# Heads' cross-attention: eight of a block's 20 tiles of exponentials masked in memory by VectorE and GpSimd instead of by a product

### What is the reference?

```python
def _L0_xattn_ref(Q, K, V, mask, W_Q, W_K, W_V, W_O):
    q = _split_heads(Q @ W_Q.T)              # 16 heads of 8
    k = _split_heads(K @ W_K.T)
    v = _split_heads(V @ W_V.T)
    scores = jnp.einsum('bhqd,bhkd->bhqk', q, k) / jnp.sqrt(jnp.float32(DK))
    scores = jnp.where(mask == 0, -jnp.inf, scores)
    weights = jnp.nan_to_num(jax.nn.softmax(scores, axis=-1), nan=0.0)
    attn = jnp.einsum('bhqk,bhkd->bhqd', weights, v)
    return attn.transpose(0, 2, 1, 3).reshape(Q.shape[0], Q.shape[1], D) @ W_O.T
```

### What does the change do?

For the parts 0 to 3 and the first half of the queries (`b == 0`), that is for 8 of the 20 tiles of a pass, the mask product is left out. Their exponentials are masked in place afterwards: capped at 2^100 and multiplied by 1 or 0. VectorE does tiles 4, 6, 12 and 14 in one operation each, placed behind maxima 6, 8, 14 and 15 (`BEHIND`); GpSimd does tiles 0, 2, 8 and 10 in two operations each. The values' products wait for both. In the preparation of a block ScalarE writes the first half of these four parts' masks as 1 + mask / 2^100.

```diff
--- before.py
+++ after.py
@@ -823,6 +823,7 @@
         v_x = sb("x_v_x", [P, KTX, GH, V])
         zero = sb("x_zero", [P, 512], BF16)
         pad = sb("x_pad", [P, NX * KTX])
+        one = sb("x_one", [P, 1])
         top = sb("x_top", [P, GH * T])
         top_rest = sb("x_top_rest", [P, GH * T])
         top_parts = sb("x_top_parts", [P, 3, GH * T], BF16)
@@ -846,10 +847,17 @@
         part_in = [sem(f"x_part_in{kt}") for kt in range(KTX)]
         top_split, top_ps, top_sb, top_in = sem("x_top_split"), sem("x_top_ps"), sem("x_top_sb"), sem("x_top_in")
         top_reset, split_s = sem("x_top_reset"), sem("x_split")
+        hidden, hidden_pool, finite = sem("x_hidden"), sem("x_hidden_pool"), sem("x_finite")
         x_ps, exp_done, pv_done = sem("x_x_ps"), sem("x_exp_done"), sem("x_pv_done")
         o_copied, o_ps, o_norm = sem("x_o_copied"), sem("x_o_ps"), sem("x_o_norm")
         oT_ps, oT_sb, y_ps, y_done = sem("x_oT_ps"), sem("x_oT_sb"), sem("x_y_ps"), sem("x_y_done")
         block = ctx.enter_context(nc.Block())
+
+
+
+        HIDE_DVE, HIDE_POOL = (1, 3), (0, 2)
+        HIDE = HIDE_DVE + HIDE_POOL
+        HALF = S // 2
 
 
         EXP0, PV0, M0, ONE = 3, KTX, NM + 1, 1
@@ -999,6 +1007,7 @@
             nc.gpsimd.memset(stage_k[:, :, :, ROWS:ROWS + 3], -1.0)
             nc.gpsimd.memset(stage_k[:, :, :, ROWS + 4:AUG], 0.0)
             nc.gpsimd.memset(zero[:], 0.0)
+            nc.gpsimd.memset(one[:], 1.0)
             nc.gpsimd.memset(v_aug[:, :, :, E:V], 1.0).then_inc(padded, 1)
             pool.wait_ge(padded, 2)
 
@@ -1011,6 +1020,23 @@
             for b in range(2):
                 pool.wait_ge(q_rest2, b + 1)
                 nc.gpsimd.tensor_copy(q_rows(2, b), q_thrice(q_rest[:, b])).then_inc(q_lo, 1)
+            _, count = block_range(pool)
+            with pool.Fori(0, count * G) as s:
+                for i, kt in enumerate(HIDE_POOL):
+                    for j in range(GH):
+                        n = 4 * kt + 2 * j
+                        there, done, small = s * 48 + 48, s * NT_X + (EXP0 + n + 1), s * 2 * len(HIDE_POOL) + (2 * i + j + 1)
+                        for value in (there, done, small):
+                            pool.compute_val(value)
+                        pool.wait_ge(padded, 3)
+                        pool.wait_ge(exp_done, done)
+                        nc.gpsimd.tensor_scalar(probs[:, n % 8, :], probs[:, n % 8, :], BIG, None, ALU.min).then_inc(finite, 1)
+                        pool.wait_ge(padded, 3)
+                        pool.wait_ge(part_in[kt], there)
+                        pool.wait_ge(padded, 3)
+                        pool.wait_ge(finite, small)
+                        nc.gpsimd.tensor_tensor(probs[:, n % 8, :], probs[:, n % 8, :], bias_T[:, kt, 0:HALF],
+                                                ALU.mult).then_inc(hidden_pool, 1)
 
         @block.scalar
         def _(act):
@@ -1044,8 +1070,15 @@
                     there = i * KTX + (kt + 1 + ONE)
                     act.compute_val(there)
                     act.wait_ge(bT_ps, there)
-                    nc.scalar.copy(bias_T[:, kt, :], bank[:, MASK_BANK[kt], :].bitcast(BF16)).then_inc(bT_sb, 1)
-
+                    turned_mask = bank[:, MASK_BANK[kt], :].bitcast(BF16)
+                    if kt in HIDE:
+                        nc.scalar.activation(bias_T[:, kt, 0:HALF], turned_mask[:, 0:HALF], ACT.Identity, scale=1.0 / BIG,
+                                             bias=one[:])
+                        nc.scalar.copy(bias_T[:, kt, HALF:S], turned_mask[:, HALF:S]).then_inc(bT_sb, 1)
+                    else:
+                        nc.scalar.copy(bias_T[:, kt, :], turned_mask).then_inc(bT_sb, 1)
+
+                act.wait_ge(padded, 3)
                 take_mask(0)
                 act.wait_ge(rest1_ok, this)
                 nc.scalar.copy(k_rows(1, GH, H), thrice(rest, H - GH)).then_inc(mid_ok, 1)
@@ -1196,6 +1229,21 @@
                 dve.wait_ge(top_ps, turned)
                 nc.vector.tensor_copy(top_rows[:], bank[0:3 * GH * T, 4, 0:P // 2].bitcast(BF16)).then_inc(top_sb, 1)
 
+            def hide(s, n):
+
+                kt = n // 4
+                there, done = s * 48 + 48, s * NT_X + (EXP0 + n + 1)
+                for value in (there, done):
+                    dve.compute_val(value)
+                dve.wait_ge(part_in[kt], there)
+                dve.wait_ge(padded, 3)
+                dve.wait_ge(exp_done, done)
+                nc.vector.scalar_tensor_tensor(out=probs[:, n % 8, :], in0=probs[:, n % 8, :], scalar=BIG,
+                                               in1=bias_T[:, kt, 0:HALF], op0=ALU.min, op1=ALU.mult).then_inc(hidden, 1)
+
+
+            BEHIND = {6: 4, 8: 6, 14: 12, 15: 14}
+
             dve.wait_ge(m_done, count * NM + M0)
             rows_of_maxima(tail, 1)
             for g in range(G - 1):
@@ -1210,6 +1258,8 @@
                             dve.compute_val(there)
                             dve.wait_ge(bias_in[n // 4], there)
                         maximum(n, (s + count) * NM + (n + 1))
+                        if n in BEHIND:
+                            hide(s, BEHIND[n])
 
                     found, turned = (s + count) * NM + (NM + M0), s + 2
                     for value in (found, turned):
@@ -1218,6 +1268,9 @@
                     dve.wait_ge(top_in, 16 * (g + 1))
                     rows_of_maxima(Chain(dve, split_s, s * 4), turned)
             normalise(G - 2)
+            with dve.Fori(count * (G - 1), count * G) as s:
+                for n in BEHIND.values():
+                    hide(s, n)
             normalise(G - 1)
             for t in range(T):
                 dve.wait_ge(y_ps, t + 1)
@@ -1367,10 +1420,14 @@
                             pe.compute_val(used)
                             pe.wait_ge(exp_done, used)
                             out = bank[:, 1 + n % 3, :]
-                            nc.tensor.matmul(out, keys_x[:AUG, kt, j, :], q_aug[:AUG, GH * g + j, b * 512:(b + 1) * 512],
-                                             start=True, stop=False)
-                            nc.tensor.matmul(out, net.ident_b[:], bias_T[:, kt, b * 512:(b + 1) * 512],
-                                             start=False, stop=True).then_inc(x_ps, 1)
+                            later = b == 0 and kt in HIDE
+                            ins = nc.tensor.matmul(out, keys_x[:AUG, kt, j, :],
+                                                   q_aug[:AUG, GH * g + j, b * 512:(b + 1) * 512],
+                                                   start=True, stop=later)
+                            if not later:
+                                ins = nc.tensor.matmul(out, net.ident_b[:], bias_T[:, kt, b * 512:(b + 1) * 512],
+                                                       start=False, stop=True)
+                            ins.then_inc(x_ps, 1)
                             if g < G - 1 and n < NM:
                                 if n == 0:
                                     there, taken = s * 16 + 16, s + 1
@@ -1386,6 +1443,16 @@
 
                             done = s * NT_X + (EXP0 + 4 * kt + 4)
                             pe.compute_val(done)
+                            if kt in HIDE_DVE:
+                                masked = s * 2 * len(HIDE_DVE) + 2 * (HIDE_DVE.index(kt) + 1)
+                                pe.compute_val(masked)
+                                pe.wait_ge(padded, 3)
+                                pe.wait_ge(hidden, masked)
+                            if kt in HIDE_POOL:
+                                masked = s * 2 * len(HIDE_POOL) + 2 * (HIDE_POOL.index(kt) + 1)
+                                pe.compute_val(masked)
+                                pe.wait_ge(padded, 3)
+                                pe.wait_ge(hidden_pool, masked)
                             pe.wait_ge(exp_done, done)
                             for c in range(4):
                                 j, b = c // 2, c % 2

```

### What does the profiler show before the change?

The page is one execution under the profiler, slowest core; times in us unless marked ns, Lnnn a source line. Parts: engine busy times, 40 slices in busy tenths (PEclk is TensorE's granted clock), DMA queues, the critical chain, the costliest instruction groups (busy, mean ns, idle before and its releaser), DMA issues. The chain is left out here.

```text
span 1116.7 us, 20252 instructions
## 1 busy us (share of the span) xinstructions
PE 909.7 (81%) x6277; PEld 497.4 (45%) x6277; DVE 682.8 (61%) x1924; ACT 563.5 (50%) x983; POOL 253.2 (23%) x275
## 2 busy tenths in 40 slices
PE   5568899964678999999999994386689999999972
PEld 2444344333452332333232224136257777777861
DVE  8677788225666676677677506544355766666652
ACT  2656566742575555555555664241034654555541
POOL 9959985022000000000000001001001222222231
PEclk8868999975888999999999998679699999999995
DMA  3776653225567555655655320000100000000000
GB/s 113 170 150 180 196 163 100 75 91 192 182 218 195 157 147 139 163 149 146 166 147 143 105 57 20 6 23 10 38 1 1 1 3 4 3 2 3 4 3 5
DMA packets 90988, 102.46 MB, mean 92 GB/s; under 512 B 35736, under 2 KB 60252, under 8 KB 90396
## 3 DMA queue, kind: packets, MB, share of 16 engines
q1 hardware_dynamic: 90104, 101.26, 32.0%
q10 hardware_dynamic: 804, 0.20, 0.1%
HBM read 90.27 MB, written 10.96 MB: 91 GB/s over the span
## 5 line engine op out<-in xcount | busy, mean ns | idle before, releaser
L1121 DVE CUSTOM_DVE_ANT_0 bank<-bank,x_bias,x_top 128x640 f32<-128x640 f32 x256 | 212.1, 889 | 64.0 <-PE bank L1268 63.5
L1082 ACT ACTIVATE x_work<-bank 128x512 f32<-128x512 f32 x320 | 182.6, 600 | 122.9 <-PE bank L1372 115.3
L724 POOL TENSOR_SCALAR r_zero<-r_raw 128x1024 bf16<-128x1024 int32 (+1 forms) x56 | 139.9, 2517 | 20.4 <-DMA r_raw<-in_mask_Bx1xSxS_ik 15.3
L1370 PE MATMUL bank<-x_q_aug,x_keys_x 96*128 96x512 bf16 x320 | 123.6, 386 | 7.8 <-DMA x_q_aug<-x_top_rows 4.5
L1372 PE MATMUL bank<-x_bias_T,ident_b 128*128 128x512 bf16 x320 | 123.2, 385 | 0.0
L409 ACT ACTIVATE a_work<-bank 128x512 f32<-128x512 f32 (+3 forms) x192 | 85.3, 495 | 51.6 <-PE bank L651 40.9
L2199 PE MATMUL bank<-Z,d_probs_T 128*128 128x128 f32 x816 | 109.2, 276 | 2.1 <-DVE d_probs_T L2176 1.1
L1266 PE MATMUL bank<-x_keys_m,x_q_aug 96*128 x256 | 102.1, 401 | 6.5 <-DVE x_top L1121 3.0
L2295 PE MATMUL bank<-ZT,d_y_T 128*128 128x512 f32 (+1 forms) x208 | 101.7, 602 | 0.7 <-ACT d_y_T L1967 0.7
L2199 PEld LDWEIGHTS bank<-Z,d_probs_T 128*128 128x128 f32 x816 | 99.3, 192 | 4.1 <-DVE d_probs_T L2176 2.3
L2164 DVE CUSTOM_DVE_ANT_0 d_scores<-bank,d_zero 128x512 f32<-128x512 f32 (+1 forms) x104 | 69.2, 670 | 48.9 <-PE bank L2295 48.6
(11 more groups left out here) (378 smaller groups left out, 1499.5 us busy)
## 6 DMA issues: line engine op xcount, KB each, us to landing
r_raw<-in_mask_Bx1xSxS_ik SPq DMA_DIRECT2D x48, 512.0 KB, 3.8
x_bias_T<-scr_bias SPq DMA_DIRECT2D x80, 256.0 KB, 2.6
x_bias<-scr_mask SPq DMA_DIRECT2D x56, 320.0 KB, 3.2
x_raw<-in_mask_Bx1xSxS_ik SPq DMA_DIRECT2D x3, 2560.0 KB, 11.1
x_keys_x<-scr_k SPq DMA_DIRECT2D x80, 48.0 KB, 2.1
scr_k<-x_k_kept SPq DMA_DIRECT2D x14, 240.0 KB, 2.3
x_keys_m<-scr_k SPq DMA_DIRECT2D x14, 240.0 KB, 2.7
Z<-in_ctx SPq DMA_DIRECT2D x5, 640.0 KB
```

The lines of the kernel that those rows point to most:

```text
L724: nc.gpsimd.tensor_scalar(self.zero[:, slot, 0:b - a], self.raw[:, n % 3, 0:b - a], 0.0, None, ALU.is_equal).then_inc(self.marked, 1)
L1082: nc.scalar.activation(probs[:, n % 8, :], bank[:, 1 + n % 3, :], ACT.Exp).then_inc(exp_done, 1)
L1121: nc.vector.tensor_tensor_reduce(out=m_bank(n), in0=m_bank(n), in1=bias[:, qt, :], scale=1.0, scalar=top[:, at:at + 1], op0=ALU.add, op1=A ...
L1370: nc.tensor.matmul(out, keys_x[:AUG, kt, j, :], q_aug[:AUG, GH * g + j, b * 512:(b + 1) * 512], start=True, stop=False)
```

### What were the times without the change?

| what | value |
|---|---|
| median of 3 runs | 1117.92 us (1114.81 to 1118.64) |
| profiled execution | 1118.48 us, span 1116.7 us |
| busy: TensorE (PE) / VectorE (DVE) | 909.7 us (81%) / 682.8 us (61%) |
| busy: ScalarE (ACT) / GpSimd (POOL) | 563.5 us (50%) / 253.2 us (23%) |
| first and last mask product (L1372) | start at 342.3 and 664.6 us |
| granted TensorE clock, 420 to 620 us | 1.00 of full speed |
| 460 to 500 us, busy PE / DVE / ACT / POOL | 38.86 / 28.17 / 22.60 / 0.00 us of 40 |

### What happened to the run time?

The kernel now needs 3.1% more time.

The changed kernel took 1152.04 us (median of 4 runs, 1149.9 to 1153.73) against 1117.64 us before (median of 4 runs here): ratio 1.031, 95% interval 1.028 to 1.034. It is slower by 34 us. The profiled execution's span is 1148.1 us (1116.7 before).

What follows compares the result with a forecast made beforehand. VectorE was taken to pace the 14 long passes, about +20 us; in the last two TensorE saves up to 3.4 us, of which GpSimd takes back 1 to 2. Forecast 1137 us, range 1120 to 1160.

Steps and rivals of the forecast that it cites:

- VectorE paces the long passes; TensorE's 27 us are mostly not on the path: In 14 long passes VectorE's back-to-back maxima set the pace; TensorE saves at most 1.7 us a pass, mostly without effect.
- Four masks a pass make a long pass 1.3 to 1.5 us longer, 20 us over 14: VectorE's four added operations, 3.0 us a pass, less what gaps and spare time absorb, lengthen each of 14 long passes.
- three masks among the maxima: In a long pass, three of VectorE's masked tiles ahead of its last maximum add 2.2 us.
- VectorE's two gaps: Two 0.83 us gaps between VectorE's maxima in a long pass absorb added work: -0.8 us and -0.2 us.
- the mask behind the last maximum: VectorE's mask after maximum 15, ahead of the split TensorE's next turn awaits, adds 0.3 us beyond the spare.
- the start of the pass: A shorter start of the next long pass gives back 0.2 us.
- The fused operation: VectorE's masking of one tile takes 0.75 us, as the nearest operation with the same shape and two tensors does.
- An estimate of 2 us for both operations of GpSimd on a tile; it takes 1 to 2 us back of 3.4 that the last two passes save: In the last two passes GpSimd's pair takes 4 us, ready barely before its product with the values, reducing TensorE's saving.
- The saving: In the last two passes, which have no maxima, TensorE's dropped mask products count: up to -3.4 us.
- The added work fits into VectorE's gaps and TensorE sets the pass: 1100 us: Rival: masks fit VectorE's gaps; TensorE saves 1.0 us in each of 14 passes, 1.7 in two; faster given 0.13.
- Contention between the two engines would only add: VectorE and GpSimd interfering with each other could only lengthen the kernel; no size was given.

### Why the direction was right and the size 15 us short

The kernel became slower by 34 us (1117.6 to 1152.0 us; forecast 1137) for two separate reasons. In the last two passes over the keys, which compute no maxima, GpSimd's masking holds back TensorE: 14.2 us. In the 14 long passes, which do, VectorE got more work than TensorE's saving gave back, and GpSimd adds a smaller part: 10.4 us in twelve of them and 4.9 in the first two. With VectorE's four tiles a pass alone masked in memory (the other tiles keeping their mask product) these twelve rose by 5.9 us and the last two passes fell by 0.4; with GpSimd's four alone the twelve rose by 2.6 and the last two by 12.6.

**"VectorE paces the long passes; TensorE's 27 us are mostly not on the path."** Right. With the eight mask products left out and no masking at all, twelve long passes shrank by 6.5 us only, from 253.4 to 246.9, and the kernel took 1113.0 us (one execution).

**"Four masks a pass make a long pass 1.3 to 1.5 us longer, 20 us over 14."** Right in kind, too high in sum: the 14 long passes rose by 15.3 us. It came out for the second pass of a pair: from one turn of the maxima to the next it went from 19.70 to 21.07 us, +1.37. Term by term: three masks among the maxima were put at +2.2 us and took 0.98 + 0.70 + 0.60 = 2.28; VectorE's two gaps were to give back 1.0 and gave 0.57 (0.83 twice before, 0.48 and 0.61 after); the mask behind the last maximum was put at +0.3 and cost nothing (1.62 us to the turn against 1.70), as TensorE had come 0.65 us late before and the mask adds 0.60; the start of the pass gave 0.24. In the first pass of a pair the handover between pairs shrank too, so that twelve long passes rose by 0.87 us each on average. The close agreement in the second pass is partly luck. The fused operation, forecast at 0.75 us, lasted 0.69 us alone and took 0.60 from start to next start, and with VectorE's masks alone a second pass took 20.67 us, with GpSimd's alone 20.11: 0.97 and 0.41 of a rise of 1.37. So 0.4 us of the rise is GpSimd's, which the forecast named only in passing and did not put into this sum. With GpSimd's work cut to one operation a tile, beside VectorE's masks as in the change, a second pass gained 0.31 us of that and stood at 20.76 us.

**"An estimate of 2 us for both operations of GpSimd on a tile; it takes 1 to 2 us back of 3.4 that the last two passes save."** This is the step that failed. By it the last two passes would have gained about 2 us, and they lost 14.2: 16 us too low, more than the whole miss of 15 us, since the long passes came out 4 to 5 us under their 20. The two operations took 2.90 us from the first tile's start to the second's, and a pair 5.7 to 6.0 us. In the passes without maxima a part of the keys had taken 2.9 us, so the product due after two parts waited 3.67 us. Four waits for GpSimd sum to 11.0 us, and in the 6 us behind each of the two long ones the granted clock was 0.56 and 0.69, where it had been 1.00. Leaving out GpSimd's first operation, the cap at 2^100, alone took the last pair from 44.4 to 28.9 us; giving GpSimd's tiles of the last pair to VectorE, which has no maxima there, took it to 28.9 us as well and the kernel to 1135.2 us, about what had been forecast. The only row behind the estimate was one product on a 128x128 tile, of 0.46 us, and it gave the first operation too little: the cap alone started 1.66 us ahead of the multiplication. The saving was over-rated too: even without any masking the last pair gained 1.3 us instead of 3.4, as TensorE there also waits for ScalarE's exponentials. The two errors, 16 us one way and 4 to 5 the other, partly cancel, and that is luck too.

**"The added work fits into VectorE's gaps and TensorE sets the pass: 1100 us."** Ruled out, since a kernel without any masking took 1113.0 us.

**"Contention between the two engines would only add."** Both operations do stretch where they meet, but in the long passes of the change it cost little. A fused operation that began at 550.54 us beside GpSimd's multiplication (549.89 to 551.05) lasted 1.05 us against 0.69 alone; the next maximum but one, at 552.94 us, waited 0.48 us for TensorE, whose products had waited for GpSimd until 551.15, so that the longer operation only used up a part of VectorE's wait. In the last two passes it counted more: there the cap of GpSimd's second tile lasted 1.81 us, beside VectorE's masks, instead of 1.48, and the long waits were 3.67 us against 3.35 with GpSimd's masks alone. The Trainium skill, "SBUF — State Buffer", section "Who interferes with whom", says that a VectorE operation with two inputs in SBUF contends with a GpSimd operation that reads SBUF; this trace agrees. By the same section an operation with at most one SBUF input, outside the two-port modes, does not; the maxima, which read their scores from PSUM and the mask from SBUF, kept their 0.89 us beside GpSimd's work, so the trace agrees there too.

For the size of GpSimd's work the Trainium skill, "GPSIMD Engine Reference", section 3.1, has 4497 ns for a two-input addition of 2048 elements, from which one estimates 1.12 us for 512. The traces show 1.13 us between the starts of two multiplications in a row, in the kernel without the cap, and 1.24 us from a multiplication to the next tile's cap in the change.

Left open: of the 4.9 us of the first pair, a wait of 1.96 us before part 0's products of its second pass follows a table load of ScalarE that delays GpSimd's first tile; with VectorE's masks alone the first pair lost 2.8 us; the rest was not traced to a cause. How much of the last pair's 14.2 us is the clock and how much the waits was not tried separately. An estimate: 11.0 us of waits, less the 1.3 us that the missing products save, leave about 4.5 us, which is what 6 us at 0.56 and 6 us at 0.69 lose if TensorE had been busy with needed work throughout.

### What carries over to other kernels?

Ask for each stage of a loop by itself what the new helper engine must deliver and by when: an operation that hides behind 14 long passes can stall the two short ones, and here those two cost 14.2 us, twelve of the long ones 10.4. Before an operation moves to an engine, find a row of that engine with the same shape and the same number of operations; an estimate from one operation on a tile a quarter as large gave 2 us where 2.9 were measured. Take the saved operation away without a replacement first: here that ceiling was 4.6 us of 1118 (one execution), less than what either engine's masking cost.

### What did the hardware show that had not been expected?

In the last two passes of the change two waits of 3.67 us were each followed by 6 us at a mean granted clock of 0.56 and 0.69, in which some matmuls of 512 columns took 0.63 us instead of 0.38: these stalls cost TensorE more than their own length. That is not so after every stall of this kind. With GpSimd's masks alone there were two waits of 3.35 us in the same places. Behind the one that ended at 655.41 us some matmuls took 0.63 us again, but behind the other the granted clock stayed at 1.00 from 675.4 to 681.0 us:

```profile
675.39 1.05 PE L1457 MATMUL bank<-x_work,x_v_x 128*9 128x512 f32 x8 [3.35 <-issue]
...
676.81 0.38 PE L1425 MATMUL bank<-x_bias_T,ident_b 128*128 128x512 bf16 x1
```

The stretch of VectorE's fused operation depends on when GpSimd's operations fall: 0.69 us alone, 0.78 and 1.05 us in the long passes of the change and 1.43 us in its last two, 1.30 us in the kernel without the cap. GpSimd lost as well: two multiplications took 2.71 us instead of 2.29. In that kernel the shorter program on GpSimd moved into VectorE's way, and the second pass of a pair kept 0.39 us more among its maxima than without any work on GpSimd.

Adding up the rows of GpSimd gives too little: 1.48 and 1.15 us are listed for the two operations, 2.63 together, while the next tile began 2.90 us after the first. Of the missing 0.27 us, 0.17 is the listed wait of the multiplication for the cap. The Trainium skill, "Perfetto Trace Analysis", section "GPSIMD Engine Instruction", advises timing its instructions by the spacing of their starts; the trace bears that out.
